# A LayerNorm's normalisation moved from ScalarE and GpSimd to VectorE in a hand-scheduled transformer kernel

## The chip, the cores and the metric

The kernel runs on one core of one Trainium2 chip. The metric is the device time of one execution in microseconds (us), lower is better. A core has five engines that run beside each other, each with its own list of instructions in a fixed order, and wait for one another through semaphores: TensorE (PE in the profile, PEld its weight loads), VectorE (DVE), ScalarE (ACT), GpSimd (POOL) and SyncE (SP), which only issues DMAs here.

## The reference

The input x is 2 sequences of 1024 tokens with 128 features. Six stages follow one another: a macaron stage, linear attention, the macaron stage again, a mixture of experts, softmax attention, the experts again. The change lies in the macaron stage, which runs twice and takes most of the time. Each has six layers of windowed attention and a gated unit:

```python
for i in range(DEPTH):                       # 6
    x = attn_layer(shift_tokens(x), Wqkv[i], q_scale[i], k_scale[i], Wo[i]) + x
    x = ffn_layer(shift_tokens(x), ln_g[i], ln_b[i], W1[i], b1[i], W2[i], b2[i]) + x

def ffn_layer(x, g, bln, W1, b1, W2, b2):
    mu = x.mean(-1, keepdims=True)
    var = ((x - mu) ** 2).mean(-1, keepdims=True)
    xn = (x - mu) / jnp.sqrt(var + 1e-05) * g + bln
    hg = xn @ W1 + b1
    a, gate = jnp.split(hg, 2, -1)
    return a * jax.nn.gelu(gate, approximate=False) @ W2 + b2
```

What is moved is `(x - mu) / sqrt(var + 1e-05)`, 128 tokens at a time. `shift_tokens` takes the second half of the features from the token before. In attention, q and k of each of 16 heads are divided by their length and rotated, each window of 32 tokens looks at itself and the window before, and all arithmetic is in float32.

## The kernel before, in words

A macaron stage works on tiles of 128 tokens: 16 tiles a layer, six layers, so 96 tiles that run through one software pipeline of 106 steps. In step s the engines work on different tiles: x = s + 3 is transposed, u = s + 2 is projected to q and k and rotated, k = s + 1 has its q and k scaled and transposed and its v projected, t = s has its scores and softmax, o = s - 1 is multiplied with v and projected out, v = s - 3 has its LayerNorm statistics taken, and z = s - 4 is normalised and transposed for the unit. The unit's three matmul groups serve four tiles at once: gates in steps with s mod 4 = 0 (L486), up in s mod 4 = 1 (L493), output in s mod 4 = 2 (L503). The step with s mod 4 = 3 has none. The order of work within a step is written out by hand for each engine, in the functions `step` of `macaron_pe`, `macaron_act`, `macaron_dve` and `macaron_pool`; nothing reorders it. In the code, L numbers are lines of the kernel before.

What matters of a step:
- PE: scores (L386), q and k projections 0 to 2 (L339), attention times v (L404), transposes of q and k (L361), projection 3, then v's two halves (L350), the transposes of the probabilities (L415), the output projection (L423), the transposes of Y and `zn` (L473, L476), and the unit's group. v's first half writes bank 3, which projection 1 used, so PE waits there until DVE's `rotate(u, 1)` has read it.
- DVE: row maxima (L650) and their subtraction (L655), the LayerNorm statistics of tile v (L661, L662), `rotate(u, 0)` (the first two L635), the aggregation (L669), the softmax denominators (L672) and their reciprocals `rden` (L675), `rotate(u, 1)` to `rotate(u, 3)` (six more L635), the sums of squares (L640, L689), and the first guess of the reciprocal roots (L697). `rotate(u, 0)` and `rotate(u, 2)` also wait for `qk_rotated`, since they overwrite what POOL's `qkr` (L736) reads.
- POOL: two `qkr` products (L736), the probabilities times `rden` (L770), two additions (L743), three Newton rounds of four small instructions for 33 reciprocal roots at once (L752 to L758): 32 head lengths and, in column 32, the LayerNorm's. Then `off` (L779), which is minus mean times reciprocal root.
- ACT: squares, Exp, copies out of PSUM; between `keep_qk(k, 0)` and the copies of attention's result `aT` (L561) the two halves of `zn` (L554, L556): Identity with scale `rn[:, 32:33]` and bias `off`. Gelu (L602) in s mod 4 = 0, each with a table load, and a table load ahead of the next Exp.
- SP: the DMAs that shift half the features of a tile by one token into `zs`; they wait for `unit_normed` of two tiles before.

At the start of each layer DVE also scales the rotation tables with eight instructions (L619).

## Time and profile before

| | |
|---|---|
| time, median of 3 runs | 4339.44 us (4338.04 to 4346.03) |
| time of the profiled execution | 4339.44 us |
| its span, first to last instruction | 4337.7 us |
| mean granted TensorE clock | 0.959 |
| PE busy | 4006.5 us, 92% |
| DVE busy | 3070.5 us, 71% |
| ACT busy | 2752.8 us, 63% |
| POOL busy | 2741.4 us, 63% |

The profile is of one execution. Busy is the time in which an engine has an instruction under way, and its share is of the span. The lists of waits say how long an engine stood idle before the instructions of a line, and which engine's instruction released it. In a timeline, instructions of one line that follow one another are merged into one row with their count, so a row of two with 3.79 us is a pair. Times are counted from the first instruction.

### The profile page before, as it was taken

To read this page: it belongs to the slowest core of one execution; us is meant where nothing else is said; L and a number is where in the kernel's file an instruction comes from. 1 tells how busy PE (TensorE), PEld (TensorE's weight loads), DVE (VectorE), ACT (ScalarE), POOL (GpSimd) and SP (SyncE) were. 2 spreads that over 40 slices of the span, in tenths; PEclk is the share of its full clock that TensorE was granted. 3 is DMA by queue.
4 is the path that set the end of the run, shared out by engine and by line. 5 is a ranking of instruction groups with operands and counts; after the bars stand their busy time and mean duration, and the time that the engine had idled before them with its cause. 6 is when DMAs were issued, how large, how long until landed. Compare 5 with 4: busy or idle time off the path is not lost.

```text
span 4337.7 us, 161987 instructions
## 1 busy us (share of the span) xinstructions
PE 4006.5 (92%) x70897; PEld 2563.2 (59%) x70897; DVE 3070.5 (71%) x5228; ACT 2752.8 (63%) x4932; POOL 2741.4 (63%) x3746
## 2 busy tenths in 40 slices
PE   5999999999999999589999999999999976999985
PEld 3666666666666666356666666666666654333333
DVE  6777777777777776577777777777777744577744
ACT  3767677777767676167777767676777742366652
POOL 5877787777777776388777777777777750000000
PEclk8999999999999999799999999999999987599997
DMA  3000000000000000000000000000000000000000
GB/s 85 5 5 25 10 25 5 10 25 9 5 25 10 25 5 10 21 4 10 25 5 9 25 10 5 25 10 25 5 10 5 5 3 0 0 1 1 1 1 10
DMA packets 75304, 53.56 MB, mean 12 GB/s; under 512 B 48472, under 2 KB 71400, under 8 KB 72944
## 3 DMA queue, kind: packets, MB, share of 16 engines
q1 hardware_dynamic: 74608, 43.28, 3.6%
q8 instruction: 558, 9.14, 0.9%
q14 instruction: 138, 1.13, 0.1%
HBM read 35.93 MB, written 1.05 MB: 9 GB/s over the span
## 4 chain that ended last, share of the span: by engine, by line
PE 75%; DVE 13%; ACT 4%; issue 4%; POOL 3%; DVEq 0%; SPq 0%; POOLq 0%; DMA 0%; ACTq 0%
PE psum L339 12%; PE psum L404 8%; PE psum L350 8%; PE psum L361 8%; PE psum L423 7%; PE psum L386 5%; DVE turn L635 4%; PE psum L415 4%; PE psum L1155 3%; PE psum L503 3%; PE psum L493 3%; PE psum L486 3%; PE psum L1124 2%; DVE den L672 2%; PE psum L1143 2%
## 5 line engine op out<-in xcount | busy, mean ns | idle before, releaser
L635 DVE TENSOR_TENSOR turn<-psum,ropes 128x512 f32<-128x512 f32 x1536 | 946.5, 674 | 82.0 <-POOL qkr L736 53.3
L743 POOL TENSOR_TENSOR turn<-turn 128x1024 f32<-128x1024 f32 x384 | 903.7, 2376 | 8.3 <-DVE turn L635 8.2
L522 ACT ACTIVATE sq<-psum 128x512 f32<-128x512 f32 x768 | 455.5, 593 | 543.9 <-PE psum L339 543.9
L339 PE MATMUL psum<-wqkv,xT 128*128 128x512 f32 x1536 | 769.3, 624 | 8.6 <-DVE turn L635 6.6
L736 POOL TENSOR_TENSOR qkr<-turn,rn 128x1024 f32<-128x1024 f32 x384 | 727.2, 1914 | 1.0
L770 POOL TENSOR_TENSOR scratch<-scratch,rden 128x1024 f32<-128x1024 f32 x192 | 365.3, 1903 | 467.3 <-DVE rden L675 467.3
L404 PEld LDWEIGHTS psum<-scratch,V 32*64 32x64 f32 x29952 | 546.6, 132 | 182.4 <-issue 181.3
L404 PE MATMUL psum<-scratch,V 32*64 32x64 f32 (+1 forms) x29952 | 591.9, 222 | 6.3 <-issue 4.4
L361 PEld LDWEIGHTS psum<-ident,qkr 128*128 128x128 f32 x3072 | 325.9, 141 | 336.2 <-ACT kT L531 155.8
L361 PE MATMUL psum<-ident,qkr 128*128 128x128 f32 x3072 | 462.8, 283 | 11.7 <-POOL qkr L736 11.5
L350 PE MATMUL psum<-wqkv,xT 128*64 128x512 f32 x1536 | 415.4, 619 | 52.4 <-DVE turn L635 52.2
L650 DVE TENSOR_REDUCE nmax<-psum 128x16 f32<-128x1024 f32 x192 | 235.1, 1224 | 308.9 <-PE psum L386 308.6
L640 DVE TENSOR_REDUCE ss<-sq 128x16 f32<-128x1024 f32 x384 | 448.4, 1209 | 0.0
L1278 DVE TENSOR_REDUCE gel<-psum 128x1 f32<-128x1024 f32 x256 | 304.1, 1220 | 164.2 <-PE psum L1124 163.4
L339 PEld LDWEIGHTS psum<-wqkv,xT 128*128 128x128 f32 x1536 | 262.9, 191 | 224.8 <-issue 182.4
L423 PE MATMUL psum<-wo,aT 128*128 128x128 f32 x3072 | 377.7, 276 | 2.6 <-ACT aT L561 2.6
L423 PEld LDWEIGHTS psum<-wo,aT 128*128 128x128 f32 x3072 | 361.4, 193 | 2.7 <-ACT aT L561 2.7
L535 ACT ACTIVATE V<-psum 128x512 f32<-128x512 f32 x384 | 229.4, 598 | 185.4 <-PE psum L350 185.4
L386 PEld LDWEIGHTS psum<-kT,qT 64*32 64x32 f32 x24576 | 253.9, 105 | 90.1 <-issue 71.2
L531 ACT ACTIVATE qT<-psum 128x512 f32<-128x512 f32 x384 | 228.7, 596 | 115.9 <-PE psum L361 115.9
L386 PE MATMUL psum<-kT,qT 64*32 64x64 f32 (+1 forms) x24576 | 285.1, 225 | 3.8 <-ACT psum L579 3.5
L1331 POOL TENSOR_SCALAR V<-V,stackc 128x1024 f32<-128x1024 f32 x8 | 9.0, 1120 | 398.4 <-DVE V L1254 398.4
(182 smaller groups left out, 6518.0 us busy)
## 6 DMA issues: line engine op xcount, KB each, us to landing
wqkv<-in_L_ffn_Wqkv_dram SPq DMA_DIRECT2D x12, 1536.0 KB, 6.9
wo<-in_L_ffn_Wo_dram SPq DMA_DIRECT2D x12, 512.0 KB, 7.4
zs<-Y SPq DMA_DIRECT2D x192, 31.8 KB
w<-in_L_ffn_W_dram SPq DMA_DIRECT2D x12, 341.0 KB
zs<-Y SPq DMA_DIRECT2D x168, 0.2 KB
w<-in_L_ffn_W_dram SPq DMA_DIRECT2D x12, 128.0 KB
rope<-in_shape_consts_dram SPq DMA_DIRECT2D x1, 1024.0 KB
X<-in_L_attn_x_dram SPq DMA_DIRECT2D x2, 512.0 KB
```

Of the source, the lines that this page charges most:

```text
L339: pe.matmul(bank[b][:, :], xT[:, n // TPB % 2, bass.ts(n % TPB, P)], wqkv[n // TILES % 2][:, INNER * w:INNER * w + INNER].rearrange("p (h ...
L350: mm = pe.matmul(bank[b][DH * e:DH * e + DH, :], xT[:, n // TPB % 2, t0:t0 + 64], wv[:, :, e, :], start=True, stop=True, skip_group_check= ...
L361: mm = pe.transpose(bank[b][:, P * j:P * j + P], qkr[:, w, P * p:P * p + P], ident[:, :])
L386: mm = pe.matmul(out, q, keys, start=False, stop=True, skip_group_check=True)
L404: mm = pe.matmul(bank[OUT_BANK[x]][DH * e:DH * e + DH, P * i + q0:P * i + q1], v[r0:r0 + WIN, blk // 2 % 2, p, :], pT[r0:r0 + WIN, p, q0:q ...
L423: mm = pe.matmul(bank[WO_BANK][:, 0:D], aT[:, p, :], wo[n // TILES % 2][:, p, :], start=(p == 0), stop=(p == PAIRS - 1))
L522: act.activation(sq[:, q // 2, q % 2, :, :], bank[QK_BANK[q]][:, :].rearrange("p (h d) -> p h d", d=RH), ACT.Square).then_inc(sem("squared ...
L635: e = dve.tensor_tensor(dst, src, tab.unsqueeze(1).broadcast_to([P, HEADS, RH]), ALU.mult)
L640: dve.tensor_reduce(ss[:, 16 * w:16 * w + 16], sq[:, w, :, :, :].rearrange("p a h d -> p h a d"), AX.XY, ALU.add).then_inc(sem("summed"), 1)
L736: pool.tensor_tensor(qkr[:, w, :].rearrange("p (h a d) -> p a h d", a=2, d=RH), turn1[:, w, :, :, :], r.unsqueeze(1).unsqueeze(3).broadcas ...
L743: pool.tensor_tensor(t1, t1, turn2[:, w, :, :, :].rearrange("p a h d -> p (a h d)"), ALU.add).then_inc(sem("added"), 1)
L770: pool.tensor_tensor(pv, pv, bc(rden[:, :], NWIN), ALU.mult).then_inc(sem("normalised"), 1)
```

## The change

The two halves of `zn` are computed by DVE as (Y - mean) x reciprocal root, with two tensor_scalar instructions that read both values per partition from `mv` and `rn`. They stand in DVE's step behind the subtraction of the maxima and ahead of the statistics of tile v, and wait for the reciprocal roots of step s - 1 and, as ACT's did, for PE's transposes of step s - 1. ACT's two activations, POOL's `off`, its buffer and its semaphore go. `bn_aggr` and the first guess wait for the new writer where they waited for `off` or for ACT.

```diff
--- before.py
+++ after.py
@@ -153,7 +153,6 @@
         aT = sb("aT", [P, PAIRS, P])
         zs = sb("zs", [P, 2, HALF])
         zn = sb("zn", [P, D])
-        off = sb("off", [P, 1])
         st6 = sb("st6", [P, 2, 6])
         mv = sb("mv", [P, 2])
         gel = sb("gel", [P, 3, 512])
@@ -547,14 +546,6 @@
                     square(u, 2)
                 if on(k):
                     keep_qk(k, 0)
-                if on(z):
-                    act.wait_ge(sem("unit_offset"), part(z, "unit_offset"))
-                    if on(z - 1):
-                        act.wait_ge(sem("mixed"), mixed(s - 1))
-                    act.activation(zn[:, 0:HALF], Y[:, z % TILES, 0:HALF], ACT.Identity, bias=off[:, :],
-                                   scale=rn[:, 32:33])
-                    act.activation(zn[:, HALF:D], zs[:, z % 2, :], ACT.Identity, bias=off[:, :],
-                                   scale=rn[:, 32:33]).then_inc(sem("unit_normed"), 1)
                 if on(o):
                     act.wait_ge(sem("attended"), part(o, "attended"))
                     for i in range(2):
@@ -656,6 +647,14 @@
                                       both.rearrange("p (e h k) -> p e h k", e=2, k=NWIN),
                                       nmax[:, :].rearrange("p (e h) -> p e h", e=2).unsqueeze(3).broadcast_to(
                                           [P, 2, PAIRS, NWIN]), ALU.add).then_inc(sem("centred"), 1)
+                if on(z):
+                    dve.wait_ge(sem("rnorm"), at.step(s - 1))
+                    if on(z - 1):
+                        dve.wait_ge(sem("mixed"), mixed(s - 1))
+                    dve.tensor_scalar(zn[:, 0:HALF], Y[:, z % TILES, 0:HALF], mv[:, 0:1], rn[:, 32:33], ALU.subtract,
+                                      ALU.mult)
+                    dve.tensor_scalar(zn[:, HALF:D], zs[:, z % 2, :], mv[:, 0:1], rn[:, 32:33], ALU.subtract,
+                                      ALU.mult).then_inc(sem("unit_normed"), 1)
                 if on(v):
                     dve.wait_ge(sem("shifted%d" % (v % 2)), at.shifted(v))
                     dve.bn_stats(st6[:, 0, :], Y[:, v % TILES, 0:HALF])
@@ -665,7 +664,7 @@
                 if on(v):
                     dve.wait_ge(sem("unit_stats"), part(v, "unit_stats"))
                     if on(z):
-                        dve.wait_ge(sem("unit_offset"), part(z, "unit_offset"))
+                        dve.wait_ge(sem("unit_normed"), part(z, "unit_normed"))
                     dve.bn_aggr(mv[:, :], st6[:, :, :]).then_inc(sem("unit_moments"), 1)
                 if on(t):
                     dve.wait_ge(sem("exp_done"), part(t, "exp_done"))
@@ -690,7 +689,7 @@
                     dve.wait_ge(sem("norms_squared"), part(u, "norms_squared"))
                 if on(v):
                     dve.wait_ge(sem("unit_var"), part(v, "unit_var"))
-                if on(z):
+                elif on(z):
                     dve.wait_ge(sem("unit_normed"), part(z, "unit_normed"))
                 if on(u - 1):
                     dve.wait_ge(sem("qk_rotated"), part(u - 1, "qk_rotated", 1))
@@ -759,7 +758,7 @@
                         sem("newton" if i < 2 else "rnorm"), 1)
 
             def step(s):
-                u, k, t, v = s + 2, s + 1, s, s - 3
+                u, k, t = s + 2, s + 1, s
                 if on(k):
                     pool.wait_ge(sem("rnorm"), at.step(s - 1))
                     scale(k, 0)
@@ -772,12 +771,6 @@
                     add(u, 0)
                     add(u, 1)
                 rsqrt(s)
-                if on(v):
-                    pool.wait_ge(sem("rnorm"), at.step(s))
-                    if on(v - 1):
-                        pool.wait_ge(sem("unit_normed"), part(v - 1, "unit_normed"))
-                    pool.tensor_scalar(off[:, :], mv[:, 0:1], rn[:, 32:33], -1.0, ALU.mult, ALU.mult).then_inc(
-                        sem("unit_offset"), 1)
 
             for s in range(FIRST_STEP, FIRST_STEP + STEPS):
                 step(s)
```

How the instructions of a whole step stand on DVE, before and after. These are rows of the first macaron, from the guess of one step to that of the next; `zn` is the normalised tile, `mv` its mean and variance, `rn` the reciprocal roots. Before:

```order
138 L697 TENSOR_SCALAR rn<-ss 128x33
139 L701 TENSOR_TENSOR Y<-psum,Y 128x128
140 L650 TENSOR_REDUCE nmax<-psum 128x16
141 L655 TENSOR_TENSOR scratch<-psum,nmax 128x2x8x64
142 L661 BN_STATS st<-Y 128x6
143 L662 BN_STATS st<-zs 128x6
144 L635 TENSOR_TENSOR turn<-psum,ropes 128x512 x2
145 L669 BN_AGGR mv<-st 128x2
146 L672 TENSOR_REDUCE den<-scratch 128x16
147 L675 RECIPROCAL rden<-den 128x16
148 L635 TENSOR_TENSOR turn<-psum,ropes 128x512 x6
```

After, with the changed kernel's line numbers:

```order
132 L696 TENSOR_SCALAR rn<-ss 128x33
133 L700 TENSOR_TENSOR Y<-psum,Y 128x128
134 L641 TENSOR_REDUCE nmax<-psum 128x16
135 L646 TENSOR_TENSOR scratch<-psum,nmax 128x2x8x64
136 L654 TENSOR_SCALAR zn<-Y,mv,rn 128x64
137 L656 TENSOR_SCALAR zn<-zs,mv,rn 128x64
138 L660 BN_STATS st<-Y 128x6
139 L661 BN_STATS st<-zs 128x6
140 L626 TENSOR_TENSOR turn<-psum,ropes 128x512 x2
141 L668 BN_AGGR mv<-st 128x2
142 L671 TENSOR_REDUCE den<-scratch 128x16
143 L674 RECIPROCAL rden<-den 128x16
```

The two TENSOR_SCALAR on `zn` are new; all that follows in the step is the same and stands two places further back.

On POOL, the end of one step's Newton rounds and the start of the next step, before:

```order
213 L756 TENSOR_SCALAR rt<-rt 128x33 [waits newton]
214 L758 TENSOR_TENSOR rn<-rn,rt 128x33 [waits newton]
215 L779 TENSOR_SCALAR off<-mv,rn 128x1 [waits unit_normed,rnorm]
216 L736 TENSOR_TENSOR qkr<-turn,rn 128x2x16x32 [waits qk_turned,added,rnorm]
217 L736 TENSOR_TENSOR qkr<-turn,rn 128x2x16x32 [waits qk_turned,added]
218 L770 TENSOR_TENSOR scratch<-scratch,rden 128x1024 [waits inverted]
```

After:

```order
207 L755 TENSOR_SCALAR rt<-rt 128x33 [waits newton]
208 L757 TENSOR_TENSOR rn<-rn,rt 128x33 [waits newton]
209 L735 TENSOR_TENSOR qkr<-turn,rn 128x2x16x32 [waits qk_turned,added,rnorm]
210 L735 TENSOR_TENSOR qkr<-turn,rn 128x2x16x32 [waits qk_turned,added]
211 L769 TENSOR_TENSOR scratch<-scratch,rden 128x1024 [waits inverted]
```

`off` is gone, and the first `qkr` product follows the last Newton instruction.

## Rows read from the trace of the kernel before

**Rows 1.** the page, the chain that ended last, by engine, share of the span
```profile
PE 75%; DVE 13%; ACT 4%; issue 4%; POOL 3%; DVEq 0%; SPq 0%; POOLq 0%; DMA 0%; ACTq 0%
```

**Rows 2.** the list of waits: engine, line, waited for, us, times, longest us
```profile
PE psum L350 <- DVE turn L635: 52.2, 71, 1.4
...
DVE rn L697 <- ACT zn L556: 8.7, 7, 3.4
```

**Rows 3.** timeline, 1029 to 1048.9: start us, us, engine line op, count [idle before]
```profile
1032.02 3.79 POOL L736 TENSOR_TENSOR qkr<-turn,rn 128x1024 f32<-128x1024 f32 x2
1032.09 1.22 DVE L655 TENSOR_TENSOR scratch<-psum,nmax 128x1024 f32<-128x1024 f32 x1
...
1034.04 1.29 DVE L635 TENSOR_TENSOR turn<-psum,ropes 128x512 f32<-128x512 f32 x2 [0.46 <-POOL qkr L736]
...
1036.73 3.61 DVE L635 TENSOR_TENSOR turn<-psum,ropes 128x512 f32<-128x512 f32 x6
...
1038.17 1.08 PE L350 MATMUL psum<-wqkv,xT 128*64 128x512 f32 x4
...
1038.76 4.70 POOL L743 TENSOR_TENSOR turn<-turn 128x1024 f32<-128x1024 f32 x2
...
1042.69 0.80 DVE L689 TENSOR_SCALAR ss<-ss 128x32 f32<-128x32 f32 x1
...
1047.95 1.91 POOL L736 TENSOR_TENSOR qkr<-turn,rn 128x1024 f32<-128x1024 f32 x1
```

**Rows 4.** timeline, 1013.5 to 1023.5, DVE, POOL and PE
```profile
1013.98 3.78 POOL L736 TENSOR_TENSOR qkr<-turn,rn 128x1024 f32<-128x1024 f32 x2
...
1016.74 1.22 DVE L655 TENSOR_TENSOR scratch<-psum,nmax 128x1024 f32<-128x1024 f32 x1
...
1018.14 1.27 DVE L635 TENSOR_TENSOR turn<-psum,ropes 128x512 f32<-128x512 f32 x2
...
1020.81 2.42 DVE L635 TENSOR_TENSOR turn<-psum,ropes 128x512 f32<-128x512 f32 x4
...
1022.83 1.08 PE L350 MATMUL psum<-wqkv,xT 128*64 128x512 f32 x4
```

**Rows 5.** timeline, 1049 to 1056, DVE alone
```profile
1050.04 1.23 DVE L655 TENSOR_TENSOR scratch<-psum,nmax 128x1024 f32<-128x1024 f32 x1
...
1053.69 1.22 DVE L672 TENSOR_REDUCE den<-scratch 128x16 f32<-128x1024 f32 x1 [0.86 <-ACT scratch L545]
```

**Rows 6.** groups by line and shape: count, busy us, mean ns, idle before
```profile
L554 ACT ACTIVATE zn<-Y,off,rn 128x64 f32<-128x64 f32 x192 | 83.1, 433 | 15.1 <-POOL off L779 15.1
...
L779 POOL TENSOR_SCALAR off<-mv,rn 128x1 f32<-128x1 f32 x192 | 77.2, 402 | 19.9
...
L805 DVE TENSOR_SCALAR Y<-X,mva,rstda 128x128 f32<-128x128 f32 x32 | 8.4, 342 | 6.8 <-POOL rstda L800 6.8
```

**Rows 7.** L689 alone: count, duration ns min/median/max, first and last start
```profile
L689 DVE TENSOR_SCALAR ss<-ss x192: 181/800/867, 48.2 to 3487.8; 128x32 f32<-128x32 f32 x192
```

**Rows 8.** timeline, 1643 to 1648.5, POOL and DVE
```profile
1643.23 4.23 POOL L736 TENSOR_TENSOR qkr<-turn,rn 128x1024 f32<-128x1024 f32 x2
...
1644.04 1.64 DVE L720 SCALAR_TENSOR_TENSOR X<-Y,X 128x512 f32<-128x512 f32 x1
```

**Rows 9.** timeline, 35.9 to 39.5, DVE and POOL
```profile
36.10 3.05 DVE L619 TENSOR_TENSOR ropes<-rope,qks 128x256 f32<-128x256 f32 x8
36.34 0.28 POOL L752 TENSOR_TENSOR rt<-rn 128x33 f32<-128x33 f32 x1 [4.72 <-DVE rn L697]
```

**Rows 10.** timeline, 296 to 303, POOL and DVE
```profile
296.85 2.91 POOL L779 TENSOR_SCALAR off<-mv,rn 128x1 f32<-128x1 f32 x1
296.86 2.76 DVE L619 TENSOR_TENSOR ropes<-rope,qks 128x256 f32<-128x256 f32 x8
...
299.72 3.78 POOL L736 TENSOR_TENSOR qkr<-turn,rn 128x1024 f32<-128x1024 f32 x2
...
300.92 1.23 DVE L655 TENSOR_TENSOR scratch<-psum,nmax 128x1024 f32<-128x1024 f32 x1
```

## The prediction

> **What bounds the kernel now.** I read the page's chain first [rows 1]: TensorE (PE) carries 75% of the chain that ended last, VectorE (DVE) 13%, ScalarE (ACT) 4%, GpSimd (POOL) 3%. So in the macaron steps time is lost only where something makes PE late. The list of waits [rows 2] says what does: PE waits for DVE's `turn` (the rotation, L635) 52.2 us in 71 places. Waits that name `zn` are small: 8.7 us for DVE. A change that takes work from ACT and gives it to DVE moves it towards the engine on which PE waits. DVE itself waits for POOL where a step is short: 0.46 us for `qkr` (L736) ahead of the first rotation [rows 3].
>
> Then I read four kinds of steps (s mod 4: the gate, up and output matmuls of the unit come in three of them, and the fourth is plain). The point where PE meets DVE is `project_v` (L350): it refills bank 3, which `rotate(u, 1)` must have read. How much later DVE may be without PE noticing is PE's start of L350 less the end of the second pair of L635, less the 0.06 us that the hand-over takes where PE does wait.
> - s mod 4 = 0 [rows 3]: six L635 from 1036.73 take 3.61, so the pair ends after 1.21 (half of the four in rows 4, 2.42) at 1037.94; PE starts at 1038.17. I take a slack of 0.15 us.
> - s mod 4 = 3 [rows 4]: 1020.81 + 1.21 = 1022.02 against 1022.83: slack 0.7 us. I take the step of the output matmuls to be alike.
> - s mod 4 = 1 [rows 5]: no slack that I count on, but DVE itself idles 0.86 us in front of `den`, since Exp on ACT ends late. What is put ahead of `rotate(u, 0)` is hidden up to 0.86 us.
>
> **The change part by part.**
>
> *Removed from ACT*: two Identity activations, 433 and about as many ns [rows 6], 0.86 us a step for 192 steps. ACT is not what PE waits for in the steady steps, so this is worth nothing there. If ACT were late at all it would show as aT (L561) waiting. At the ends of the two macarons, where `zn` stood behind a Gelu and its table load, DVE's 8.7 us of waits for `zn` go [rows 2]. I credit 8 us.
>
> *Removed from POOL*: `off` (L779), 0.40 us as a mean, since ten long ones are in it [rows 6]. The next `qkr` starts about 0.22 us sooner after the reciprocal root.
>
> *Added to DVE*: two tensor_scalars 128x64, SBUF to SBUF, ahead of `bn_stats`, `rotate(u, 0)` and so of `den`, `rden`, `rotate(u, 1)`, POOL's normalisation and everything behind them. By themselves: 32 like them of 128x128 keep DVE busy 8.4 us, 0.26 us each [rows 6]; two of half the width are bounded by 0.52 us above and by twice 0.13 (the spacing, if width were all) below. I take 0.45 us. That would be covered in three of four steps (0.45 < 0.7, and < 0.86) and would cost 0.2 to 0.3 us in the fourth. The waits that stand before them (`rnorm` and `mixed` of the step before) are over by then.
>
> *What they run beside* is the expensive part. When L655 ends at 1033.31 POOL is in the first of its two `qkr` products (1032.02, 3.79 for the pair) [rows 3], and the trace shows that a tensor_scalar of this kind cannot run beside a POOL tensor_tensor. L689 (128x32, SBUF to SBUF) takes 181 ns at the least and 800 as the median of 192 [rows 7]. In rows 3 it starts at 1042.69 and ends at 1043.49; POOL's two L743 end at 1038.76 + 4.70 = 1043.46. It ends when POOL ends. Today that costs nothing, because what follows it waits for POOL anyway. The new two stand where waiting costs.
>
> The Trainium skill ("SBUF — State Buffer", section "Who interferes with whom") says the same and why: VectorE's second port pair is GpSimd's, a tensor_scalar in a two-port mode takes all of it, and the loser blocks for a whole instruction. For L689 the trace agrees. The same section lets a DVE instruction with one SBUF input outside those modes run free, and if that were the case of the new two, the sum would be that of R1 below.
>
> Who goes first at the seam between two POOL instructions? L720 (two SBUF inputs) starts at 1644.04 in the middle of the first of two `qkr`, takes 1.64 us, ends at 1645.68, and the pair takes 4.23 us instead of 3.78 [rows 4, 8]: DVE got in between the two POOL instructions. The other way round, POOL's small L752 of 0.28 us gets in between two of eight back-to-back L619 at 36.34 [rows 9], while `off` at 296.85 stayed shut out for all eight (2.91 us) [rows 10]. I read this as first come, first served, with the `off` case against it. Then, in the s mod 4 = 0 step, the first new instruction goes in after the first `qkr`, and the second, which asks only after that, comes behind the second `qkr`.
>
> *The price in the s mod 4 = 0 step.* Now: `rotate(u, 0)` starts at 1034.04. With the change: in the step before, `rotate(u, 0)` starts 0.45 us later and POOL's chain behind it too, less 0.22 for `off`, so the `qkr` pair ends at 1032.02 + 3.79 + 0.23 = 1036.04. The first new instruction delays it by 0.1, the second ends 0.05 after it, the two bn_stats put 0.18 between, as from L655's end at 1017.96 to L635 at 1018.14 [rows 4]: 1036.37, that is 2.33 us later. Less the slack of 0.15: 2.18 us for PE. POOL's next normalisation, adds and roots move with it, so nothing is made up later in the cycle.
>
> *In the other steps.* s mod 4 = 3: L655 ends at 1017.96, the `qkr` pair at 1017.76 [rows 4]: POOL is free, 0.45 us inside 0.7. s mod 4 = 1: L655 ends at 1051.27, the pair (from 1047.95, 3.79 long) at 1051.74 now and less 0.1 with POOL and PE both moved: 0.38 stalled and 0.28 for what is left, 0.66 inside 0.86 [rows 3, 5]. The same for the output step: 0.66 inside 0.7. Each covered by 0.05 to 0.2 us only; if those fail together it costs some 10 us.
>
> *At the layer boundaries* (10 steps, five in each macaron), L655 ends at 302.15 and the `qkr` pair at 299.72 + 3.78 = 303.50 [rows 10]: stalled 1.36, and 0.27 behind it, with no slack since the ropes were scaled first: 1.6 x 10 = 16 us. If `qkr`, now first in line in place of `off`, gets in among the eight L619, up to 3.8 us more each. I take 20 us.
>
> Sum: 46 steps (23 in each macaron, from s = 4 to s = 92) x 2.18 = 100; + 20; - 8: +112 us. The profiled execution took 4339.44 us (span 4337.7), which is also the median of three runs, so the forecast is 4451 us.
>
> **Rivals.**
>
> *R1, no stall (the pointer form does not take the port).* For it: no row shows a tensor_scalar with two per-partition scalars beside POOL work. Against it: L689. Price: s mod 4 = 0 loses 0.23 - 0.15 = 0.08 us (46 x 0.08 = 4), the boundaries 0.45 x 10 = 4.5, the ends give 8 back: 4340 us, no change.
>
> *R2, a stall, but both new instructions go in at the seam.* For it: rows 10, where back-to-back DVE work kept POOL out; the two are issued back to back. Then `rotate(u, 0)` starts 0.55 us later (0.23 from POOL's shift, 0.05 and 0.2 for the two, 0.18 for bn_stats, less the 0.11 that separate it from `qkr` now), costs 0.4 to 0.5 after slack, 46 x 0.45 = 21, + 16 at the boundaries, - 8: 4368 us.
>
> *R3, faster.* One mechanism: in the s mod 4 = 0 step DVE idles 0.46 us for `qkr` [rows 3]. If both new instructions fit into that idle time (unstalled, 0.26 us for the pair, the low bound) and POOL starts 0.22 us sooner, nothing in the cycle is late, `rotate(u, 0)` starts up to 0.2 us sooner there, and the ends give 8 to 12 us: 4330 us. It decides only if there is no stall and the pair costs less than about 0.3 us. At the most PE's 52.2 us of waits could go, which bounds the gain.
>
> **How the numbers follow.** Stall with the second instruction behind `qkr`: 0.50, 4451 us (its own range 4415 to 4475: cover failing or the boundaries at their price of 38; below, if the first delay is less). R2: 0.23, 4368. R1: 0.17, 4340. R3: 0.06, 4330. The last 0.04 is for a larger loss than the top. The range leaves out what lies above 4480 and below 4338: some 0.15 together. A measurement of this kernel tells a change from none at about 0.2%, 8.7 us: faster is under 4331, same up to 4348. Faster 0.05; same 0.17 (R1 with its scatter); slower 0.78 (the forecast, R2, part of R1 and the rest).
>
> **What would show it.** In the profile of the changed kernel the first of the two `zn` tensor_scalars on DVE should have a duration far above its minimum wherever it begins inside a `qkr`, and should end within 0.1 us of a `qkr`'s end; in one step of four the second should last about 1.9 us. PE's waits for `turn` should rise from 52.2 us to about 150, nearly all at L350 in the s mod 4 = 0 step, about 2.2 us each; DVE's wait for `qkr` should vanish. The time from one `qkr` pair to the next, 15.93 us in rows 3 (1032.02 to 1047.95), should go to about 17.8 there. The forecast is wrong if both `zn` instructions last about 0.3 us everywhere (R1), if the second never lasts over a microsecond (R2), or if the time is lost but PE waits elsewhere, at L361 for ACT or at the transpose of `zn` (L476).

## The result, and the profile of the changed kernel

The changed kernel takes 4460.87 us as the median of 4 runs (4457.67 to 4473.66), against 4340.45 us (4338.04 to 4346.03, 4 runs) of the kernel before: ratio 1.0275, interval 1.0247 to 1.0305. That is slower by 120 us. The forecast was 4451 us. The profiled execution of the changed kernel took 4477.24 us, 138 us more than that of before.

The page of the changed kernel, its line of busy times and its line of the chain by engine:

```profile
PE 4041.9 (90%) x70897; PEld 2574.2 (58%) x70897; DVE 3321.2 (74%) x5612; ACT 2634.5 (59%) x4548; POOL 2698.0 (60%) x3554
...
PE 66%; DVE 18%; issue 7%; ACT 4%; POOL 4%; DVEq 0%; SPq 0%; POOLq 0%; DMA 0%; ACTq 0%
```

PE's share of the chain fell from 75% [rows 1] to 66%, DVE's rose from 13% to 18%. DVE is busy for 74% of the span, so its busy share alone shows no bound. The list of waits says where PE is held (engine, line, waited for, us, times, longest us):

```profile
PE psum L349 <- DVE turn L626: 126.9, 114, 1.5
...
PE psum L338 <- DVE turn L626: 39.1, 64, 2.7
...
DVE turn L626 <- POOL qkr L735: 20.0, 9, 6.0
```

PE's wait for `turn` at `project_v` was 52.2 us [rows 2]; it is 126.9 now, and 39.1 us stand at L338, in `project_qk`, which the prediction had not named. In the kernel before that second wait was small:

```profile
PE psum L339 <- DVE turn L635: 6.6, 6, 2.7
```

DVE's waits for `qkr` fell to 9, none of them in the s mod 4 = 0 step.

The two new instructions, each line alone (count, duration in ns as min/median/max, first and last start in us):

```profile
L654 DVE TENSOR_SCALAR zn<-Y,mv,rn x192: 296/525/1519, 129.0 to 3678.7; 128x64 f32<-128x64 f32 x192
...
L656 DVE TENSOR_SCALAR zn<-zs,mv,rn x192: 300/303/1954, 130.2 to 3678.9; 128x64 f32<-128x64 f32 x192
```

The same instruction takes 0.30 us or up to 1.95 us, by where it falls. Then the timeline of one s mod 4 = 0 step, of the kind of rows 3 (start us, us, engine, line, operation, count, and in brackets the idle time before):

```profile
785.23 1.22 DVE L646 TENSOR_TENSOR scratch<-psum,nmax 128x1024 f32<-128x1024 f32 x1
...
785.44 3.78 POOL L735 TENSOR_TENSOR qkr<-turn,rn 128x1024 f32<-128x1024 f32 x2
...
786.38 1.03 DVE L654 TENSOR_SCALAR zn<-Y,mv,rn 128x64 f32<-128x64 f32 x1
787.32 1.95 DVE L656 TENSOR_SCALAR zn<-zs,mv,rn 128x64 f32<-128x64 f32 x1
...
789.46 1.26 DVE L626 TENSOR_TENSOR turn<-psum,ropes 128x512 f32<-128x512 f32 x2
...
790.77 1.13 PE L338 MATMUL psum<-wqkv,xT 128*128 128x512 f32 x2 [0.45 <-DVE turn L626]
...
793.40 1.08 PE L349 MATMUL psum<-wqkv,xT 128*64 128x512 f32 x4 [1.50 <-DVE turn L626]
...
803.11 3.78 POOL L735 TENSOR_TENSOR qkr<-turn,rn 128x1024 f32<-128x1024 f32 x2
```

POOL's two `qkr` products run from 785.44 to 789.22, about 1.9 us each, so the first ends near 787.35. The first `zn` ends at 787.41, 0.06 us later. The second then meets the second product and ends at 789.27, 0.05 us after that one's end. Only then come the two statistics and the rotation, and PE has waited 0.45 + 1.50 us. The rotation begins 3.01 us after the subtraction L646 has ended (789.46 less 786.45). In rows 3 that distance was 0.73 us (1034.04 less 1033.31). I call it the gap from here on.

At a layer boundary (timeline, POOL and DVE):

```profile
599.16 6.45 POOL L735 TENSOR_TENSOR qkr<-turn,rn 128x1024 f32<-128x1024 f32 x2
...
599.21 2.76 DVE L610 TENSOR_TENSOR ropes<-rope,qks 128x256 f32<-128x256 f32 x8
...
604.40 1.26 DVE L654 TENSOR_SCALAR zn<-Y,mv,rn 128x64 f32<-128x64 f32 x1
```

The eight rope products shut out the first `qkr`, as they had shut out `off` [rows 10]: the pair takes 6.45 instead of 3.78 us, 2.67 more, and the first `zn` ends at 605.66, 0.05 after the pair. So `qkr` did not get in among the eight products, which the prediction had held possible at up to 3.8 us more each.

Adding up all steps of both macarons, from one subtraction to the next (sums over the steps s = 4 to 93 of each macaron, worked out from the timeline of the two profiled executions), the 138 us lie so (a layer boundary is a step with s mod 16 = 14):

| steps | count | before, sum us (median) | after, sum us (median) | difference us |
|---|---|---|---|---|
| s mod 4 = 0 | 46 | 825.5 (17.95) | 931.1 (20.01) | +105.6 |
| s mod 4 = 1 | 46 | 854.0 (18.22) | 854.5 (18.22) | +0.5 |
| s mod 4 = 2, no boundary | 34 | 614.0 (18.05) | 619.7 (18.05) | +5.7 |
| s mod 4 = 3 | 44 | 675.9 (15.37) | 681.4 (15.37) | +5.5 |
| layer boundaries | 10 | 173.2 (17.32) | 197.6 (19.45) | +24.4 |
| what lies ahead, between and behind | | 1195.1 | 1191.2 | -3.9 |

A median says nothing of the odd steps. Each step set against the same step of the kernel before, and sorted by whether PE's granted clock fell to 1.2 GHz in it, the sums split further. The clock fell in nine of the 46 s mod 4 = 0 steps, which lost 33.2 us (3.69 each); the other 37 lost 72.4 (1.96 each). It fell in five of the ten boundary steps, which lost 17.4 us (3.48 each); the other five lost 7.0 (1.40 each). It fell in no step with s mod 4 = 1, 2 or 3. Of the 11.2 us lost with s mod 4 = 2 and 3, 7.0 lie in four steps, s = 6 and s = 7 of each macaron, 1.74 us each. There the pair of stalls is as long as in an s mod 4 = 0 step; this is the second `zn` of s = 6:

```profile
165.72 1.95 DVE L656 TENSOR_SCALAR zn<-zs,mv,rn 128x64 f32<-128x64 f32 x1
```

### The profile page after: what moved, and what is told of

Same layout as the page of the kernel before. It is cut to its first block, busy times and chain, and to the rows that moved or that the text cites. A ratio compares the mean times of both kernels' runs of the same rounds, so it can differ in the third digit from the quotient of the medians.

```text
span 4475.5 us, 161417 instructions
## 1 busy us (share of the span) xinstructions
PE 4041.9 (90%) x70897; PEld 2574.2 (58%) x70897; DVE 3321.2 (74%) x5612; ACT 2634.5 (59%) x4548; POOL 2698.0 (60%) x3554
## 3 DMA queue, kind: packets, MB, share of 16 engines
q14 instruction: 133, 1.09, 0.1%
## 4 chain that ended last, share of the span: by engine, by line
PE 66%; DVE 18%; issue 7%; ACT 4%; POOL 4%; DVEq 0%; SPq 0%; POOLq 0%; DMA 0%; ACTq 0%
PE psum L338 8%; PE psum L349 8%; PE psum L360 7%; PE psum L422 7%; DVE turn L626 6%; PE psum L385 5%; PE psum L403 5%; PE psum L414 3%; DVE den L671 3%; PE psum L1148 3%; PE psum L502 3%; PE psum L485 3%; PE psum L1117 2%; PE psum L492 2%; PE psum L1136 2%
## 5 line engine op out<-in xcount | busy, mean ns | idle before, releaser
L338 PE MATMUL psum<-wqkv,xT 128*128 128x512 f32 x1536 | 766.7, 622 | 40.9 <-DVE turn L626 39.1
L735 POOL TENSOR_TENSOR qkr<-turn,rn 128x1024 f32<-128x1024 f32 x384 | 753.8, 1984 | 15.1
L349 PE MATMUL psum<-wqkv,xT 128*64 128x512 f32 x1536 | 430.2, 639 | 127.1 <-DVE turn L626 126.9
L360 PEld LDWEIGHTS psum<-ident,qkr 128*128 128x128 f32 x3072 | 336.6, 144 | 350.9 <-ACT kT L530 153.7
L360 PE MATMUL psum<-ident,qkr 128*128 128x128 f32 x3072 | 474.9, 289 | 13.8 <-POOL qkr L735 13.8
L338 PEld LDWEIGHTS psum<-wqkv,xT 128*128 128x128 f32 x1536 | 262.3, 190 | 260.0 <-issue 183.9
L552 ACT ACTIVATE aT<-psum 128x512 f32<-128x512 f32 x384 | 208.4, 596 | 147.1 <-PE psum L403 147.1
```

What stands on the lines that cost most here:

```text
L338: pe.matmul(bank[b][:, :], xT[:, n // TPB % 2, bass.ts(n % TPB, P)], wqkv[n // TILES % 2][:, INNER * w:INNER * w + INNER].rearrange("p (h ...
L349: mm = pe.matmul(bank[b][DH * e:DH * e + DH, :], xT[:, n // TPB % 2, t0:t0 + 64], wv[:, :, e, :], start=True, stop=True, skip_group_check= ...
L360: mm = pe.transpose(bank[b][:, P * j:P * j + P], qkr[:, w, P * p:P * p + P], ident[:, :])
L735: pool.tensor_tensor(qkr[:, w, :].rearrange("p (h a d) -> p a h d", a=2, d=RH), turn1[:, w, :, :, :], r.unsqueeze(1).unsqueeze(3).broadcas ...
```

## The experiments

My theory is the forecast's: the pointer form of tensor_scalar (its two scalars are read per partition from SBUF) cannot run beside a POOL product; the first of the two goes in at the seam between the two `qkr`, the second waits for the second `qkr`. Against it stand the simpler accounts, by which the price goes with the work put on DVE, or with the number of new instructions, so that half of them costs half. Each diff is against the changed kernel unless it says otherwise. The times of a batch share their runs of the kernel before, whose median was 4336.9 us for e4_one, e5b_dummy, e6_accum and e9_seams, 4332.82 for e1_behind, e3_half, e5a_bn and e8_both, and 4333.92 for e10_second_free and e11_first_free. Of the ten expected ranges four held (e4_one, e10_second_free, e11_first_free, e5a_bn); e6_accum and e9_seams came out faster than theirs, e1_behind, e3_half, e5b_dummy and e8_both slower.

### The form alone: the accumulator variant (e6_accum)

```diff
-                                      ALU.mult)
+                                      ALU.mult, accum_out=zx[:, 0:1])
...
-                                      ALU.mult).then_inc(sem("unit_normed"), 1)
+                                      ALU.mult, accum_out=zx[:, 1:2]).then_inc(sem("unit_normed"), 1)
```

> The changed kernel with an accumulator output added to both tensor_scalars (nobody reads it); the work and the place are the same or slightly more. The Trainium skill (SBUF - State Buffer, Who interferes with whom) exempts that form from the two-port modes. Theory S with that rule: no stall, both instructions 0.3 to 0.5 us everywhere, time 4340 to 4360. If what stalls them is not the two-port mode but any VectorE instruction there, or if the accumulator form uses the port too: 4455 to 4500.

Measured: 4332.24 us (4322.92 to 4369.51, 10 runs), ratio 0.9996 (0.9963 to 1.0028), 8 us below the expected range. The first line alone (the second is alike, 330/334/339 ns), and then a step's timeline:

```profile
L655 DVE TENSOR_SCALAR_CACHE_REDUCE zn<-Y,mv,rn x192: 322/329/339, 128.3 to 3551.3; 128x64 f32<-128x64 f32 x192
...
753.90 3.79 POOL L736 TENSOR_TENSOR qkr<-turn,rn 128x1024 f32<-128x1024 f32 x2
...
754.79 0.33 DVE L655 TENSOR_SCALAR_CACHE_REDUCE zn<-Y,mv,rn 128x64 f32<-128x64 f32 x1
...
755.05 0.33 DVE L657 TENSOR_SCALAR_CACHE_REDUCE zn<-zs,mv,rn 128x64 f32<-128x64 f32 x1
...
755.91 1.29 DVE L627 TENSOR_TENSOR turn<-psum,ropes 128x512 f32<-128x512 f32 x2 [0.26 <-POOL qkr L736]
```

Of 192 instructions of each line none took more than 339 ns, though each of the step's begins inside the `qkr` pair. So the same operands, read at the same place by an instruction that does more, cost nothing that the time shows: the 120 us are the stall and not the work. One reserve belongs to this: in this form `zn` does not hold what the plain form writes, and the kernel's output is off by 0.022 relative. Why is not shown. The form serves here to read the time; it is no cure as it stands. This is the regime of the rival R1, and it lands where R1 said (4340), within 8 us. The Trainium skill ("SBUF — State Buffer", section "Who interferes with whom") says that tensor_scalar can take the port pair shared with GpSimd, but not in the form that also writes out its accumulator, and that the loser blocks for the whole instruction. By both clauses the trace agrees: 0.33 us in the one form, up to 1.95 in the other.

### One instruction for both halves (e4_one)

```diff
-        Y = sb("Y", [P, TILES, D])
+        YZ = sb("YZ", [P, TILES + 1, D])
...
+                    both = two_blocks(own, D * (TILES - z % TILES) + HALF * (z % 2))
+                    dve.tensor_scalar(zn[:, :].rearrange("p (a d) -> p a d", a=2), both, mv[:, 0:1], rn[:, 32:33],
+                                      ALU.subtract, ALU.mult).then_inc(sem("unit_normed"), 1)
```

`Y` and `zs` lie in one buffer, so that one access pattern of two blocks reads both halves.

> The changed kernel with both halves of zn in one tensor_scalar of 2x64 columns instead of two of 64 (Y and zs lie in one buffer, the same elements are read and written). Theory S (each instruction is shut out of the port by whole POOL instructions and served at the next seam): in the s mod 4 = 0 step the one instruction ends 0.05 us after the first qkr, nothing waits for the second qkr, rotate(u, 0) starts some 0.3 us after the first qkr; 4350 us (4335 to 4370). Theory W (the 0.5 us of work on VectorE in that place is what costs, or its position in the order): nearly the same work in the same place, 4440 to 4465.

Measured: 4352.17 us (4332.9 to 4372.93, 10 runs), ratio 1.0037 (1.0008 to 1.0066). The instruction alone, and one s mod 4 = 0 step:

```profile
L657 DVE TENSOR_SCALAR zn<-YZ,mv,rn x192: 331/546/1350, 128.5 to 3559.0; 128x128 f32<-128x128 f32 x192
...
542.31 3.79 POOL L736 TENSOR_TENSOR qkr<-turn,rn 128x1024 f32<-128x1024 f32 x2
...
543.52 0.78 DVE L657 TENSOR_SCALAR zn<-YZ,mv,rn 128x128 f32<-128x128 f32 x1
```

The same 128 columns in the same stalling form, and 105 of the 120 us are gone (15.3 are left; ratio 1.0037 against 1.0275). The one instruction is stalled only for the rest of the first `qkr`, ends 0.08 us after it, and the median step is back at 17.95 us. What remains is at the boundaries: their ten steps sum to 192.7 us, 19.5 more than before.

### Which of the two pays (e10_second_free, e11_first_free)

The accumulator form for the second instruction only, and for the first only:

```diff
--- e10_second_free
-                                      ALU.mult).then_inc(sem("unit_normed"), 1)
+                                      ALU.mult, accum_out=zx[:, 1:2]).then_inc(sem("unit_normed"), 1)
--- e11_first_free
-                                      ALU.mult)
+                                      ALU.mult, accum_out=zx[:, 0:1])
```

> The changed kernel with the accumulator output on the second tensor_scalar alone, so the first keeps the form that takes the port and the second does not. (The accumulator form writes other values to that half of zn.) Theory S, the price is the second seam: the first ends 0.05 us after the first qkr, the second follows at once in 0.33 us, loss of the s mod 4 = 0 step 0.3 to 0.5 us: 4355 us (4338 to 4372). Theory H, each stalled instruction brings half of the loss: 4395 us.

> The mirror image: the accumulator output on the first tensor_scalar alone. (Again other values in that half of zn.) Theory S: the first runs beside the first qkr, the second asks while that is still going and ends 0.05 us after it: as fast as the run before, 4350 us (4335 to 4370). Theory H: 4395 us. If the place of the second instruction alone made it slow, it keeps its 1.95 us and the time is 4440 to 4460.

Measured: second free 4364.14 us (4359.21 to 4395.38, 10 runs), ratio 1.0079 (1.0052 to 1.0107); first free 4342.09 (4331.89 to 4358.4, 10 runs), ratio 1.002 (0.9996 to 1.0044). Timeline with the second free:

```profile
762.77 3.79 POOL L736 TENSOR_TENSOR qkr<-turn,rn 128x1024 f32<-128x1024 f32 x2
763.65 1.08 DVE L655 TENSOR_SCALAR zn<-Y,mv,rn 128x64 f32<-128x64 f32 x1
764.65 0.33 DVE L657 TENSOR_SCALAR_CACHE_REDUCE zn<-zs,mv,rn 128x64 f32<-128x64 f32 x1
```

and with the first free:

```profile
756.43 3.78 POOL L736 TENSOR_TENSOR qkr<-turn,rn 128x1024 f32<-128x1024 f32 x2
...
757.66 0.73 DVE L657 TENSOR_SCALAR zn<-zs,mv,rn 128x64 f32<-128x64 f32 x1
```

Each stalling instruction, when it is the only one, waits for the rest of the first `qkr`: it ends at 764.73 and 758.39, and half of the pair is over at 764.67 and 758.32. What costs 1.95 us is not a place in the code but coming after another instruction that has used up the seam. An account by halves would have had the two kernels alike and some 60 us above before; neither is. A stall that ends at the first seam costs 0.17 to 0.52 us a step in these two (medians 18.12 and 18.47 against 17.95) and nothing in e4_one; a second stall behind it brings the loss to 2.06.

### Half of the change (e3_half)

Against the kernel before: the first half goes to DVE, the second stays on ACT, and `off` stays on POOL.

```diff
-                    act.activation(zn[:, 0:HALF], Y[:, z % TILES, 0:HALF], ACT.Identity, bias=off[:, :],
-                                   scale=rn[:, 32:33])
...
+                    dve.tensor_scalar(zn[:, 0:HALF], Y[:, z % TILES, 0:HALF], mv[:, 0:1], rn[:, 32:33], ALU.subtract,
+                                      ALU.mult).then_inc(sem("half_normed"), 1)
```

> The kernel before with the first half of zn alone on VectorE, in the place of the change; ScalarE keeps the second half and GpSimd off. Theory S: the one instruction goes in at the seam between the two qkr, so the price is 0.2 us in 46 steps and 1.4 at ten layer boundaries: 4360 us (4340 to 4375). Theory W: half the work, half the loss, 4395 to 4405.

Measured: 4393.14 us (4373.7 to 4428.52, 4 runs), ratio 1.0128 (1.0087 to 1.0169). The time lies where the account by halves put it, with 1.03 us lost in each s mod 4 = 0 step; the trace does not show that:

```profile
545.07 3.78 POOL L743 TENSOR_TENSOR qkr<-turn,rn 128x1024 f32<-128x1024 f32 x2
...
545.69 1.34 DVE L662 TENSOR_SCALAR zn<-Y,mv,rn 128x64 f32<-128x64 f32 x1
```

It ends at 547.03; half of the pair is over at 546.98 and the whole at 548.85. So it goes in at the seam. The s mod 4 = 0 steps lost 0.52 us each as a median (16.8 us in all), not 1.03, and the boundaries 23.1. Of the rest of that profiled execution's 89 us, 36 lie from s = 94 of the second macaron on (878.7 us against 842.7), where the edit touches only the macaron's last steps; the same part differs by 30 us among the profiled executions of the other kernels here (816.6 to 846.7). The windows of this part, of the kernel before and of e3_half, show the reason in the granted clock (the number ahead of the DMA share):

```profile
3495.00:4337.70 842.70, 673.59 (x4052) 318.52 (x4048) 473.35 (x708) 378.56 (x701) 83.63 (x157) 0.85 0.01 2
...
3548.00:4426.70 878.70, 711.00 (x4090) 334.29 (x4089) 475.22 (x714) 378.28 (x695) 83.27 (x157) 0.80 0.01 2
```

DVE's and ACT's work is the same within 2 us, PE's took 37 us more at a lower clock: e3_half spent 346 us of this part at 1.2 GHz, the kernel before 260, and e8_both, with the shortest part (816.6), 199. Whether the other three runs (4373.7 to 4408.61) have a share of it no trace tells. By its time alone this run would have confirmed the wrong account, and it missed the range of mine (4340 to 4375); the rows decide.

### The stall added with nothing taken away (e5b_dummy)

Against the kernel before: two tensor_scalars of the same form, which write to a tile that nobody reads; ACT and POOL keep all their work.

```diff
+                if on(z):
+                    dve.wait_ge(sem("rnorm"), at.step(s - 1))
+                    dve.tensor_scalar(zx[:, 0:HALF], Y[:, z % TILES, 0:HALF], eps[:, 0:1], eps[:, 1:2], ALU.subtract,
+                                      ALU.mult)
+                    dve.tensor_scalar(zx[:, HALF:D], Y[:, z % TILES, HALF:D], eps[:, 0:1], eps[:, 1:2], ALU.subtract,
+                                      ALU.mult)
```

> The kernel before, all as it was (ScalarE writes zn, GpSimd off), plus two tensor_scalars of 128x64 with two per-partition scalars on VectorE in the place where the change put them; they read Y and write a buffer that nobody reads. Theory S: as slow as the changed kernel or a little slower, since off stays on GpSimd: 4465 us (4440 to 4485), with the second of the two at about 1.95 us in s mod 4 = 0. Theory W: the same as S if it is VectorE's time, 4345 to 4365 if what costs is that zn changed hands (its waits, its later readers).

Measured: 4522.42 us (4493.62 to 4543.37, 4 runs), ratio 1.0399 (1.0337 to 1.0461), 186 us more than before and above the expected range. A step's two instructions, and PE's wait for `turn` at `project_qk`:

```profile
722.78 3.78 POOL L743 TENSOR_TENSOR qkr<-turn,rn 128x1024 f32<-128x1024 f32 x2
...
723.22 1.52 DVE L662 TENSOR_SCALAR zx<-Y,eps 128x64 f32<-128x64 f32 x1
724.66 1.95 DVE L664 TENSOR_SCALAR zx<-Y,eps 128x64 f32<-128x64 f32 x1
...
PE psum L340 <- DVE turn L636: 59.3, 64, 2.6
```

The pair of stalls is that of the change, and the first is longer (1.52 against 1.03): with `off` still there `qkr` starts 0.70 us after the start of DVE's subtraction (722.78 and 722.08) instead of 0.21 (785.44 and 785.23), which moves the seam away. The median step is 20.53 us against 20.01, and 46 x 0.5 = 23 us of the 65 that this kernel takes above the changed one. I put this down to `off`, which the change removes; e3_half and e4_one, with one stalling instruction each, with and without `off`, differ by 0.52 us a step too. No run takes away `off` alone. A further part is PE's clock, below.

### DVE work of another form (e5a_bn)

Against the kernel before: four batch-norm statistics at the place of the two tensor_scalars, 0.6 us of DVE work a step, each instruction with one input from SBUF.

```diff
+                if on(z):
+                    dve.wait_ge(sem("rnorm"), at.step(s - 1))
+                    for i in range(4):
+                        dve.bn_stats(zx[:, 8 * i:8 * i + 6], Y[:, z % TILES, 0:HALF])
```

> The kernel before, all as it was, plus four BN_STATS of 128x64 on VectorE in the place of the change (about 0.56 us of VectorE's time from SBUF, with one input and no two-port mode; nobody reads the result). Theory S: no stall; 0.56 less 0.15 of slack in the s mod 4 = 0 step, covered elsewhere: 46 x 0.41 = 19, boundaries 6: 4362 us (4343 to 4378). Theory W: as the changed kernel or worse, 4455 to 4480.

Measured: 4356.0 us (4339.12 to 4368.87, 8 runs), ratio 1.0058 (1.0034 to 1.0082).

```profile
757.66 3.78 POOL L741 TENSOR_TENSOR qkr<-turn,rn 128x1024 f32<-128x1024 f32 x2
758.35 0.59 DVE L663 BATCH_NORM_STATS2 zx<-Y 128x6 f32<-128x64 f32 x4
```

Four of them in 0.59 us inside the first `qkr`: unstalled. This is the price of plain DVE work put there, 0.34 us a step (median 18.29), a sixth of what the change costs for about as much DVE work (two of 0.30 us by themselves).

### More seams (e9_seams)

Each `qkr` product is split in two, so that POOL hands over three times within the pair instead of once.

```diff
-                pool.tensor_tensor(qkr[:, w, :].rearrange("p (h a d) -> p a h d", a=2, d=RH), turn1[:, w, :, :, :],
...
+                for a in range(2):
+                    e = pool.tensor_tensor(qkr[:, w, :].rearrange("p (h a d) -> p a h d", a=2, d=RH)[:, a, :, :],
```

> The changed kernel with each of the two qkr products split into two instructions of half the size (four seams instead of two, the same elements). Theory S: the second tensor_scalar waits for a half product, about 1.0 us instead of 1.95, and the loss of the s mod 4 = 0 step falls from about 2.05 us to 1.1 to 1.3; GpSimd pays some 0.1 us a step for the extra starts: 4415 us (4395 to 4435). If the port is held for the whole pair or the stall is not tied to instructions: 4455 to 4475, the extra starts added.

Measured: 4383.96 us (4377.85 to 4397.02, 4 runs), ratio 1.0108 (1.0057 to 1.0159): better than expected by 31 us.

```profile
767.18 4.07 POOL L736 TENSOR_TENSOR qkr<-turn,rn 128x512 f32<-128x512 f32 x4
767.88 0.40 DVE L654 TENSOR_SCALAR zn<-Y,mv,rn 128x64 f32<-128x64 f32 x1
768.20 1.08 DVE L656 TENSOR_SCALAR zn<-zs,mv,rn 128x64 f32<-128x64 f32 x1
```

The products are 1.02 us long now. The first `zn` ends at 768.28, after the first of them; the second at 769.28, after the second (0.06 us after 769.22). What the second one costs is the length of one POOL instruction, as S has it. Halving that instruction took 1.5 of the 2.06 us away where 0.75 to 0.95 were expected: the second stall shrank by 0.87 us (1.95 to 1.08), and the first by 0.63 (1.03 to 0.40), which I had left out. POOL needs 0.29 us more for the pair.

### Behind the rotation instead of ahead of it (e1_behind, e8_both)

The two tensor_scalars (e1_behind) or the one over both halves (e8_both) stand behind `rotate(u, 0)`.

```diff
+                if on(u):
+                    rotate(u, 0)
                 if on(z):
                     dve.wait_ge(sem("rnorm"), at.step(s - 1))
...
-                if on(u):
-                    rotate(u, 0)
```

> The changed kernel with the same two tensor_scalars moved behind rotate(u, 0), ahead of the aggregation, where GpSimd has finished or is about to finish its qkr pair. Theory S: in s mod 4 = 0 the first waits 0.3 us for the second qkr, the second nothing; about 0.55 us ahead of the denominators there, less 0.15 of slack, times 46 is 18; in the other steps 0.45 us inside 0.7 to 0.86; boundaries 5, ends -4: 4352 us (4335 to 4370). Theory W (VectorE's time ahead of rotate(u, 1) is what costs): the same work ahead of the same rotation, 4440 to 4465.

> One tensor_scalar for both halves of zn, and behind rotate(u, 0): the two cures together. Theory S: in s mod 4 = 0 it ends 0.05 us after the second qkr, 0.3 us later than the denominators start now, nearly all inside the slack; 4340 us (4325 to 4355), no better than the kernel before, since TensorE is busy without a gap in the steady steps and ScalarE's and GpSimd's time was not what it waited for. If the time taken from ScalarE and GpSimd is worth something, 4300 to 4325.

Measured: e1_behind 4384.85 us (4380.37 to 4407.41, 4 runs), ratio 1.0136 (1.0098 to 1.0173); e8_both 4362.21 (4351.19 to 4383.15, 6 runs), ratio 1.0082 (1.0053 to 1.0111). Both lie above their ranges, the first 33 and the second 22 us above what was expected, and one instruction behind the rotation is worse than one ahead of it (0.80 us a step against 0.00 in the table below). Timeline of e1_behind:

```profile
763.89 3.79 POOL L735 TENSOR_TENSOR qkr<-turn,rn 128x1024 f32<-128x1024 f32 x2
...
765.91 1.29 DVE L626 TENSOR_TENSOR turn<-psum,ropes 128x512 f32<-128x512 f32 x2 [0.86 <-POOL qkr L735]
...
767.12 0.61 DVE L660 TENSOR_SCALAR zn<-Y,mv,rn 128x64 f32<-128x64 f32 x1
...
767.65 0.30 DVE L662 TENSOR_SCALAR zn<-zs,mv,rn 128x64 f32<-128x64 f32 x1
...
768.18 1.17 DVE L671 TENSOR_REDUCE den<-scratch 128x16 f32<-128x1024 f32 x1
```

Two things are in these rows. The rotation waits for the first `qkr` by itself (0.86 us), so what stands behind it meets the second `qkr` and stalls (0.61, ending 0.05 after 767.68), now in front of `den`. That stall was expected, at 0.3 us, and with both instructions 0.55 us ahead of `den`; `den` comes 0.95 us later (2.27 against 1.32 in the table below). Ahead of the rotation the stall would have lain in time in which DVE waits anyway; that time is idle now. The other thing I had left out: what is late on DVE comes back through POOL: `qkr` begins 0.33 us after the subtraction (763.89 and 763.56), where in rows 3 it began 0.07 ahead of it, so the rotation is later too (gap 1.12 instead of 0.73).

### One number that orders them all

In every s mod 4 = 0 step I took the gap (end of the subtraction to the start of `rotate(u, 0)`) and, behind it, the distance from that start to `den`; medians of 46 steps of each profiled execution. The loss is the median step less 17.95 us.

| kernel | gap | to `den` | both, more than before | loss a step | difference |
|---|---|---|---|---|---|
| before | 0.73 | 1.32 | | | |
| e4_one | 0.88 | 1.30 | 0.13 | 0.00 | 0.13 |
| e6_accum | 1.04 | 1.32 | 0.31 | 0.14 | 0.17 |
| e11_first_free | 1.09 | 1.30 | 0.34 | 0.17 | 0.17 |
| e5a_bn | 1.24 | 1.32 | 0.51 | 0.34 | 0.17 |
| e10_second_free | 1.43 | 1.30 | 0.68 | 0.52 | 0.16 |
| e3_half | 1.44 | 1.30 | 0.69 | 0.52 | 0.17 |
| e9_seams | 1.49 | 1.30 | 0.74 | 0.57 | 0.17 |
| e8_both | 0.93 | 2.08 | 0.96 | 0.80 | 0.16 |
| e1_behind | 1.12 | 2.27 | 1.34 | 1.18 | 0.16 |
| the change | 2.98 | 1.30 | 2.23 | 2.06 | 0.17 |
| e5b_dummy | 3.48 | 1.30 | 2.73 | 2.58 | 0.15 |

Whatever was added, wherever, the step loses what DVE's chain loses, less 0.15 to 0.17 us; e4_one's 0.13 lies inside that and costs nothing. This agrees with the slack of PE at `project_v` that the prediction took from rows 3 as 0.15.

## Where the prediction held and where it did not, point by point

- *The stall and the order at the seam*: as forecast, by its own test. The first `zn` ends 0.06 us after a `qkr`, the second takes 1.95 us in all 46 s mod 4 = 0 steps (and, not forecast, in s = 6 and 7 of each macaron). e6_accum shows that the form makes the stall; e4_one, e10_second_free and e11_first_free show that it takes two of them to lose the second `qkr`. R2 (both at the seam) and R1 are excluded by the same rows.
- *The price of the s mod 4 = 0 step*: 2.33 less 0.15 = 2.18 us forecast, 2.23 (the table's 2.98 and 1.30, against 0.73 and 1.32) less 0.17 = 2.06 measured. One piece of it was wrong in kind: the second `qkr` was to be delayed by 0.1 us by the first `zn`. The pair took 3.78 us, as in rows 3; nothing was delayed. Without that piece the sum is 2.08.
- *Where PE waits*: forecast 150 us for `turn`, nearly all at `project_v`. Measured are 166.0 us in the two places (126.9 + 39.1, before 52.2 + 6.6). The step missed was where: 0.45 of a step's 1.95 us fall at L338, the projection ahead of `project_v`, since its bank waits for the first pair of rotations. PE was late for both, so the sum did not change.
- *The other signs*: the time from one `qkr` pair to the next was to go from 15.93 to about 17.8 us and went to 17.67 (785.44 to 803.11). DVE's waits for `qkr` were to vanish: in the s mod 4 = 0 step they did, but 20.0 us in 9 other places are left.
- *The other steps covered*: held for most. The medians of s mod 4 = 1, 2 and 3 did not move at all (18.22, 18.05, 15.37), though the cover was thin, as said. DVE's idle time for `den` is the cover that was spent: it fell to 10.8 us (row below) from 40.5 in the kernel before. It failed in s = 6 and 7 of each macaron, where both stalls occur: 7.0 us, at full clock. The prediction had read one step of each kind and taken the rest to be alike. With 4.7 us in other steps the covered steps lost 11.7 us where nothing was in the sum.
- *The layer boundaries*: forecast 1.6 us each, taken as 2.0 with a part for `qkr` getting in among the products, which it did not; 1.40 each is what the five steps at full clock lost. The measured 24.4 us are ten times that and 10.4 us more in the five steps in which the clock fell. The other kernels show the same: e6_accum, which stalls nowhere, lost 0.52 each in seven steps and 2.09 to 2.14 in the three with the clock down, e4_one 1.21 in six and 2.68 to 3.99 in the four with it down.
- *The ends*: forecast to give back 8 us; the last row of the table has 3.9. Between the macarons 3.6 us came back (223.7 to 220.1, both with 65 us of it at 1.2 GHz), ahead of the first 0.8. Behind the second it is 0.7 more (842.7 to 843.4), but there the changed kernel's execution spent 277 us at 1.2 GHz against 260, which hides what the second end gave. So whether the 8 was too much is open. DVE's waits for ACT's `zn` are gone; PE's own waits for `zn`, which had not been read, fell only from 12.3 to 8.7 us (rows below).
- *PE's clock*: not in the sum at all, and no reason given. It cost 15.6 us in the nine s mod 4 = 0 steps (33.2 less 9 x 1.96) and 10.4 at the boundaries: 26 us of the profiled execution. That it is the clock is read from the steps themselves: those in which it did not fall lost 1.96 and 1.40 us on the average (last section).

Two more rows of the list of waits of the changed kernel, and one of the kernel before (the last):

```profile
DVE den L671 <- ACT scratch L544: 10.8, 46, 0.4
...
PE psum L475 <- DVE zn L656: 8.7, 4, 3.0
...
PE psum L476 <- ACT zn L556: 12.3, 6, 2.9
```

So the mechanism was as forecast, and that the time came out within 10 us of the forecast is in part luck, since errors of both signs met. For the profiled execution they are: too much by 10 us in the s mod 4 = 0 steps at full clock (46 x 1.96 = 90 instead of 100) and by 6 at the boundaries (14 instead of 20); too little by 26 for the clock, by 12 for steps taken as covered, and by 4 at the ends. That makes 26 us too little: its 138 us stand against the 112 forecast. The median of the runs lies 16 us below that execution, which had a lower mean granted clock than each of the four (0.954 against 0.956 to 0.960); how their loss divides no trace tells.

## What to carry to other kernels

Before an operation is moved to VectorE, find which GpSimd instruction will be running at its place, and whether the operation's form shares the port: if it does, its price is the rest of that instruction, and for a second one behind it the whole of the next one. Then merge the two into one, or take a form that does not share the port; each alone won back nearly all of the loss here, though neither beat the kernel before, and the accumulator form wrote other values here, so it is not a replacement without more work. And put a number on the slack of the chain behind the place (0.16 us here), because all of the delay beyond it is paid in full. A step of each kind is not enough to say that the others are covered: the first steps of a stage can have another rhythm, as s = 6 and 7 had here.

## What the runs showed of the hardware that was not expected

*PE's clock fell in steps where it had not fallen before.* The windows of the changed kernel (stretch, its length, busy us and count of PE, PEld, DVE, ACT, POOL, mean granted clock, DMA share, GB/s) and below them the first macaron of the kernel before:

```profile
180.00:1650.00 1470.00, 1403.64 (x28252) 942.71 (x28251) 1175.47 (x1973) 954.14 (x1626) 1081.84 (x1368) 0.99 0.05 13
636.00:657.00 21.00, 19.00 (x225) 11.37 (x224) 15.31 (x23) 11.85 (x20) 16.21 (x23) 0.84 0.02 3
785.00:805.00 20.00, 18.05 (x353) 11.52 (x353) 15.27 (x24) 13.98 (x23) 15.46 (x21) 1.00 0.02 4
```

```profile
180.00:1650.00 1470.00, 1448.81 (x29501) 978.32 (x29502) 1118.61 (x1894) 1048.91 (x1869) 1149.53 (x1513) 1.00 0.05 14
```

Two steps with nearly the same waits of PE (0.45 and 1.50 us; 0.50 and 1.50): in that of 785 the clock stayed at 2.4 GHz, in that which begins at 637.33 it dropped to 1.2 GHz for 6.8 us, and the step took 23.03 instead of 20.0 us. In the macaron steps s = 4 to 93 of the profiled execution there are 14 such stretches, 58 us together, nine in s mod 4 = 0 steps and five at layer boundaries; before there was none. e5b_dummy, whose steps lose most, has 36 of them with 126.3 us, 22 in s mod 4 = 0 steps and one at each boundary. The kernels that lose at most 1.2 us a step have 0 to 7, none in an s mod 4 = 0 step: all lie at boundaries or in step 91. Why the clock falls in some of the steps with the same waits and not in others the rows do not tell. So a wait of 2 us on PE can cost more than 2 us: the nine steps lost 3.69 us on the average where the others lost 1.96.

*The handover at a seam costs POOL nothing.* POOL's second `qkr` is not put off by the instruction that goes in between: the pair takes 3.78 or 3.79 us in all of these kernels that leave it whole, where L720, with 1.64 us and two SBUF inputs, had made it 4.23 [rows 8].

*Who goes first is not settled by who asked first.* The second `zn` began with the second `qkr` and waited for its end. At the boundary the first `qkr` began at 599.16, while DVE was at work, and was kept out for all eight products L610, while small POOL instructions had got in between such products [rows 9]. No run here tells those two apart; it stays open.
